# The third part of each expert's first-layer weights, loaded with 128 rows in place of 97

**Trace summary.** The page is one execution under the profiler, slowest core; times in us unless marked ns, Lnnn a source line. Parts: engine busy times, 40 slices in busy tenths (PEclk is TensorE's granted clock), DMA queues, the critical chain, the costliest instruction groups (busy, mean ns, idle before and its releaser), DMA issues.

```text
span 1045.0 us, 19606 instructions
## 1 busy us (share of the span) xinstructions
PE 906.0 (87%) x5994; PEld 836.5 (80%) x5995; DVE 589.1 (56%) x1200; ACT 477.1 (46%) x950; POOL 321.2 (31%) x416
## 2 busy tenths in 40 slices
PE   5888989999999999886798555578999999999993
PEld 3667878887887878785698555578999999999993
DVE  3777676776868686783755432454444444444431
ACT  4454453646455454541333322234555555555551
POOL 3012131303021121310517760000454444454443
PEclk9999999999999999998698867889999999999997
DMA  8410060605032184222326455321333333333332
GB/s 275 130 61 1 2 228 0 227 0 197 30 125 102 40 322 154 87 78 74 96 63 203 156 175 188 109 89 31 47 50 49 53 49 47 51 50 49 49 53 23
DMA packets 57302, 99.60 MB, mean 95 GB/s; under 512 B 10425, under 2 KB 45850, under 8 KB 55330
## 3 DMA queue, kind: packets, MB, share of 16 engines
q1 hardware_dynamic: 40018, 78.03, 22.8%
q0 software_dynamic: 15456, 18.75, 10.0%
q10 hardware_dynamic: 1792, 2.36, 0.7%
HBM read 72.51 MB, written 49.09 MB: 116 GB/s over the span
## 4 chain that ended last, share of the span: by engine, by line
PE 46%; issue 13%; DVE 13%; DMA 13%; POOL 5%; SPq 4%; ACT 4%; POOLq 0%; DVEq 0%; ACTq 0%
PE psum L136 17%; PE psum L1128 13%; PE psum L1576 12%; DMA x_in<-x3t 10%; DMA out<-y_slot,tokens 2%; SPq L504 2%; DVE row_max L1656 2%; DVE rope L1716 1%; PE psum L1419 1%; POOL out L729 1%; SPq L458 1%; DVE u_t L1711 1%; DVE probs L1659 1%; ACT x L833 1%; DVE att L1678 1%
## 5 line engine op out<-in xcount | busy, mean ns | idle before, releaser
L1576 PE MATMUL psum<-w_sb,h_t 128*128 x936 | 158.6, 326 | 0.0
L136 PE MATMUL psum<-xs_t_hi,ws_hi 128*128 128x256 f32 x330 | 105.1, 318 | 55.7 <-ACT xs_t_rest L948 34.6
L729 POOL DMA_INDIRECT out<-y_slot,tokens x78 | 125.4, 1607 | 89.4 <-ACT y_slot L1096 55.8
L1576 PEld LDWEIGHTS psum<-w_sb,h_t 128*128 128x128 f32 x936 | 151.2, 190 | 0.3 <-issue 0.3
L136 PEld LDWEIGHTS psum<-xs_t_hi,ws_hi 128*128 128x128 f32 x330 | 67.4, 204 | 58.0 <-ACT xs_t_rest L948 47.5
L136 PE MATMUL psum<-xs_t_rest,ws_rest 97*128 97x256 f32 x330 | 97.5, 295 | 0.0
L136 PE MATMUL psum<-xs_t_lo,ws_hi 128*128 128x256 f32 x330 | 97.4, 295 | 0.0
L136 PE MATMUL psum<-xs_t_hi,ws_lo 128*128 128x256 f32 x330 | 97.0, 294 | 0.0
L136 PE MATMUL psum<-xs_t_both,ws_both 128*128 128x256 f32 x330 | 97.0, 294 | 0.0
L608 POOL TENSOR_TENSOR coef<-coef,minus_half 128x4 f32<-128x4 f32 x8 | 8.2, 1021 | 246.5 <-DVE coef L1694 246.5
L2134 DVE TENSOR_SCALAR h_t<-psum 128x512 f32<-128x512 f32 x39 | 27.0, 692 | 80.5 <-PE psum L136 80.5
(11 more groups left out here) (271 smaller groups left out, 2456.7 us busy)
## 6 DMA issues: line engine op xcount, KB each, us to landing
slot_rows<-pad_rows SPq DMA_DIRECT2D x8, 3104.0 KB, 14.4
w_sb<-patches SPq DMA_DIRECT2D x7, 1536.0 KB, 6.6
x_slot<-slot_rows SPq DMA_DIRECT2D x40, 194.0 KB, 2.5
w_sb<-w POOLq DMA_DIRECT2D x8, 576.0 KB, 7.5
w_raw<-w SPq DMA_DIRECT2D x10, 384.0 KB
out_rows<-h_of_groups SPq DMA_DIRECT2D x16, 192.0 KB, 3.3
out<-out_rows SPq DMA_DIRECT2D x16, 192.0 KB
h_of_groups<-h SPq DMA_DIRECT2D x6, 384.0 KB, 2.5
```

The costliest lines, as they stand in the source:

```text
L136: m = pe.matmul(out, stationary[i], moving[i], start=(i == 0), stop=(i == 4))
L729: pool.indirect_dma_start(out=d["out"], out_offset=bass.IndirectOffsetOnAxis(ap=tokens[:, j:j + 1], axis=0), in_=y_slot[:, j, 1, :], in_of ...
L1576: m = pe.matmul(psum[:, j, 0:EMB], h_t[par][:, c, P * j:P * j + P], w2[:, bass.ds(e, 1), c, :].rearrange("p a n -> p (a n)"), start=(c == ...
```

**Old kernel.**

| what | value |
|---|---|
| median of 3 runs | 1046.8 us (1045.37 to 1052.93) |
| profiled execution, its own time | 1046.79 us |
| its span | 1045.0 us |
| PE busy | 906.0 us (87%) |
| DVE, ACT, POOL busy | 56%, 46%, 31% |
| DMA bytes | 99.60 MB, mean 95 GB/s |
| share of `x_in<-x3t` in the chain that ended last | 10% |
| granted TensorE clock, mean | 0.946 |

**Reference program.**

```python
def _L0_ffn_ref(x, Wr, W1, b1, W2, b2, sW1, sb1, sW2, sb2):
    xf = x.reshape(-1, Dx)                       # 4096 tokens x 192
    logits = xf @ Wr.T                           # 8 experts
    topv, idx = jax.lax.top_k(logits, 2)
    gate_k = jax.nn.softmax(topv, axis=-1)
    gates = jnp.zeros(...).at[jnp.arange(T)[:, None], idx].add(gate_k)
    h = jax.nn.relu(jnp.einsum('td,ehd->teh', xf, W1) + b1)   # 192 -> 768
    y = jnp.einsum('teh,edh->ted', h, W2) + b2                # 768 -> 192
    moe = jnp.einsum('te,ted->td', gates, y)
    sh = jax.nn.relu(xf @ sW1.T + sb1) @ sW2.T + sb2          # shared part
    return moe + 0.1 * K * sh
```

**Patch.** The third part is loaded with all its 128 rows, as the first two are. The loaded bytes of one expert go from 1,059 to 1,152 KB. What reads the buffer still reads 97 rows of it.

```diff
             raw = w1_raw[RAW_OF[e]]
-            for i, n in ((0, P), (1, P), (2, REST)):
-                sp.dma_start(raw[i][0:n], d["w1"][e, 0:n, i, :]).then_inc(w1_in[RAW_OF[e]], 16)
+            for i in range(3):
+                sp.dma_start(raw[i], d["w1"][e, :, i, :]).then_inc(w1_in[RAW_OF[e]], 16)
```

**After the run.** Faster: a run takes 6.7% less time than it did.

The changed kernel takes 978.21 us (median of 4 runs, 974.75 to 980.2) against 1046.74 us before. The ratio is 0.9331, with a 95% interval of 0.9284 to 0.9378: 68.5 us less. The profiled execution after took 974.75 us, with a span of 972.9 us, 72.1 us under the span before.

What follows compares the result with a forecast made beforehand. The prediction took the landing of `x_in` to bound the shared part. It summed 57 us from the eight halves and 10 us from the first stall to 67 us off 1046.8, about 980 us, range 963 to 1001 us.

Steps and rivals of the forecast that it cites:

- the wait for `x_in` as the bound: In the shared part, ScalarE waits for the landing of `x_in` 7 times, 75.1 us in all.
- the third part's one engine: In those waits, the 97-row part's 291 KB on one engine of 16 take about 11 us at 26 GB/s.
- the piece of `x_in` lands behind the transfer: On the engine carrying the 97-row part, the piece of `x_in` lands after that part's about 11 us.
- the largest number of engines up to 16 that divides its slowest dimension: For the third part's load, this count was to be 1 engine for 97 rows and 16 for 128.
- eight halves: Between 562.91 and 695.60 us, 132.7 us were to fall to 75.5 us, 57 us less.
- each of the six 10 us: The six halves with a load ahead were to take about 10 us each: 7.75 and some 2 us.
- a remaining wait for `x_in`: In each of the six halves, a full load at 300 GB/s still keeps `x_in` back some 2 us.
- The stall behind the first weight load: Near 483 to 495 us, it overlaps other work; 10 of its 12 us were counted as gained.
- the DMA work of 74 us: From 554 to 706 us, 152 x 0.49 = 74 us with all engines busy was to bar a larger gain.
- The slower case: 93 KB more at 26 GB/s add 3.6 us in 7 waits, 1072 us; slower by over 1% had chance 0.02.

**Why the prediction was right.**

The main cause of the measured 68.5 us: a load of 97 rows went to one of the 16 DMA engines, where it moved 25 to 26 GB/s, and the input of the next half (`x_in`), issued behind it in the same queue, was not complete before it. With 128 rows it is spread over the engines. ScalarE's waits for that input fell from 75.1 to 1.4 us.

- The prediction read the wait for `x_in` as the bound, and the third part's one engine as its reason, from a stretch in which the DMA share was 0.06. This held, though not every stretch of the waits looks so: from 610 to 615 us of the kernel before PE, VectorE and ScalarE stood still too, at a share of 0.91, as other transfers moved. With the same 97 rows loaded as 96 and 1 the kernel took 979.04 us, and with 127 rows, one fewer than the change loads, 1077.17 us.
- It also said that the piece of `x_in` lands behind the transfer. This held: with the third part in ScalarE's queue, where it was no faster, an `x_in` issued 23 us after a third part landed 3.8 us before ScalarE got that part. The kernel still took 1051.18 us (one run), as ScalarE then waited 78.6 us for the weights.
- By the Trainium skill, page "DMA: Bandwidth & Descriptors", section "Why a DMA increments its semaphore by 16 and not by 1", a transfer uses the largest number of engines up to 16 that divides its slowest dimension. The times agree for every row count that ran: 96 with 1 (979.04 us) and 128 (978.21 us), by the rule 16 engines; 105 (981.82 us), by the rule 15, of which the runs show only that it was more than two; 106 (999.33 us), two engines by its share of 0.13; 97 and 127 (1046.74 and 1077.17 us), one engine by their share of 0.06 to 0.07.
- The prediction took eight halves (steps of 256 tokens) of the shared part, six of them with a weight load ahead of their input. It put the eight at 75.5 us and they took 74.4, but the split was off. It gave each of the six 10 us, of which 2 us were to be a remaining wait for `x_in`. That step failed: waits for `x_in` came to 1.4 us in all, and three of the six took 7.94 to 8.18 us, much as the two without a load (8.82 and 7.05). The other three took 14.09, 10.21 and 10.12 us for other reasons. PE was busy for 13.66 us of the first, at a granted clock of 0.76, 2.2 us of it with the products that choose the experts of the last group. In the second it stood still for 2.36 us until VectorE was done, and in the third it was busy for 10.03 us at a clock of 0.91. So it was in part luck that the sum came out within 1.1 us.
- The stall behind the first weight load was put at 10 us. By the second `x_in` behind that load 10.8 us were gained, and 11.6 up to the eight halves. The issue of one `x_in` there took 11.78 us, which the prediction did not name.
- The sum had no term for the clock. From the first load to the eight halves PE ran the same 530 matmuls in 75.8 busy us instead of 80.8, while the granted clock went from 0.85 to 0.92, and in the eight halves some 7 us went with the clock.
- The prediction held that the DMA work of 74 us barred a larger gain. That step was wrong: the 74 us were those of a stretch of 152 us, 19 us longer than the eight halves. In the halves themselves the DMA work was 132.7 x 0.47 = 62 us before and 74.4 x 0.80 = 59 us after. What became the limit was PE, busy for 96% of them.
- The slower case, 93 KB more on a single engine for 1072 us, did not come with 128 rows; with 127 rows, 90 KB more on one engine, 1077.17 us were measured.

**What to carry to other kernels.**

Look in the windows for stretches in which the DMA share stays near 1/16 while engines wait: here that was a transfer on one engine, and its row count told why. The row counts with a large divisor up to 16 (96, 105 and 128) were the fast ones, so choose such a count, if need be by loading rows that nobody reads or by splitting one row off; 8 more rows (105 for 97) were worth 66 us here. A transfer that is not urgent itself can still be the bottleneck, if something urgent is issued behind it in the same queue.

**What the runs showed of the hardware beyond this.**

Here a transfer that is stuck on one engine also held the issuing engine. In the kernel before, one `x_in` issue, behind two experts' weights, took 11.78 us where its median is 0.478 us; after the change none took over 1.45 us. These are the 32 issues of each (ns: least, median, most):

```profile
L504 SPq DMA_DIRECT2D x_in<-x3t x32: 332/478/11777, 419.4 to 696.0; - x32
```

```profile
L504 SPq DMA_DIRECT2D x_in<-x3t x32: 327/422/1452, 418.5 to 624.0; - x32
```

The longest such issue took 15.04 us with 127 rows, 5.27 with 106, 1.34 with 105 and 1.10 with 96 and 1. With the third part in ScalarE's queue it hit a compute engine. ScalarE's timeline in that run:

```profile
486.05 0.54 ACTq L965 DMA_DIRECT2D w_raw<-w  x1
486.69 2.08 ACTq L965 DMA_DIRECT2D w_sb<-w  x1
...
488.98 12.44 ACTq L917 DMA_DIRECT2D h_of_groups<-h  x1
...
501.54 1.86 ACT L833 ACTIVATE x<-h,coef 128x192 f32<-128x192 f32 x4 [11.16 <-issue]
```

The store at 488.98 us, issued behind two transfers of 97 rows, took 12.44 us to issue, and ScalarE's next work began only at 501.54 us, after 11.16 us of idling that the profile puts down to issue.
